# Mixture of experts around a channel-mixing block: the expert-pair loops written out, register values loaded singly

## The chip, the cores and the metric

The kernel runs on one core of a Trainium2 chip. The metric is the device time of one execution in microseconds (us): 458.3 us is the median of three runs of the kernel before (456.66 to 459.73). Six parts of the core matter here. TensorE (PE) multiplies matrices; its weight loads are recorded apart (PEld). VectorE (DVE) and ScalarE (ACT) work elementwise. GpSimd (POOL) issues the gathers and scatters. SyncE (SP) issues the plain transfers. Each engine has a sequencer that takes that engine's instructions in their order: it waits for semaphores, runs register operations and branches, and passes the rest on to the engine.

## The reference

The input x has 1,024 tokens of 256 channels. Three residual steps follow each other, with a layer norm ahead of each:

```python
x = x + 0.5 * ffn(layernorm(x))
x = x + attn(layernorm(x))      # projections, sigmoid gates, channel mix
x = x + 0.5 * ffn(layernorm(x))
```

`ffn` is a mixture of 32 experts with one shared expert. For each token a router chooses the four experts with the highest scores, and gives each a weight:

```python
logits = flat @ router_w.T
scores = sqrt(softplus(logits))
_, idx = top_k(scores + expert_bias, 4)
topv = take_along_axis(scores, idx, axis=1)
topv = topv / (topv.sum(-1, keepdims=True) + 1e-20)
# an expert, and the shared one:
g, u = clip(x @ wg.T, -7, 7), clip(x @ wu.T, -7, 7)
y = silu(g) * u @ wd.T          # 256 -> 2 x 128 -> 256
```

Everything is computed in float32.

## The kernel before, in words

The same mixture code is built twice, for f = 0 and f = 1 (`mixture(f)` in each engine's program), with the attention stage between.

**Slots, tiles, pairs.** Four choices of 1,024 tokens make 4,096 slots, sorted by expert and cut into 32 tiles of 128 slots (`ST`). An expert's slots may begin or end inside a tile, so the work is a list of 63 pairs (`NPAIR` = 32 + 32 - 1), each an expert with a tile; along the list either the expert or the tile moves on by one. Which it is depends on the data. VectorE therefore writes two tables to SBUF during each mixture, `e_tab` with the expert number of every pair (from column 2 on) and `t_tab` with its tile number (from column 1 on).

**One pair.** The four engines pass a pair on by semaphores:

- ScalarE copies the pair's token tile, already transposed, from `xsT_all` to one of two buffers `xsT` (`copy_x`, L807). The tile number is a register value.
- TensorE multiplies it by the expert's gate and up weights (`gate_up`, L554: four weight loads and four matmuls). The expert number is a register value and picks the weights in SBUF.
- VectorE clips the product (L1140), ScalarE takes the Silu (L815), VectorE multiplies the halves and leaves out slots that the expert doesn't own (`gate`, L1146).
- TensorE transposes the result (`turn_hid`, L563), ScalarE copies it out of PSUM (`copy_hid`, L811), TensorE multiplies it by the expert's down weights (`down`, L568), with the expert number in a register again.
- VectorE adds the product to the tile's row of outputs `y_all` (`add_y`, L1160). The tile number is a register value.

TensorE's order inside the loop interleaves pairs: hidden transposition of pair j, gate-and-up of pair j + 2, down of pair j. In the first part it also transposes a token tile per pair (`turn_x`, L538), which GpSimd has gathered from memory (L394). From pair 32 on GpSimd scatters a finished output tile per pair to memory (L402), after the y addition that it waits for.

**The loops.** `pairs(at, count, ...)` issues `count` pairs. Each engine runs 4 pairs peeled (`PEELED`), then rounds of 8 (`UNROLL`) in a hardware loop (`Fori`), then the last three. TensorE and ScalarE have two loops, three rounds with token tiles and four without; VectorE has one of seven. At the top of every round an engine loads all the register values of that round in one instruction: TensorE twelve expert numbers (`experts_of`, L546), ScalarE eight tile numbers (L800), VectorE twelve (L1150). The peeled pairs load eight, four and eight; the last three pairs load eight on TensorE and four on VectorE; four are loaded ahead of the first pair on TensorE and ScalarE. Semaphore values inside a loop depend on the round, so they are computed in registers (`pe.lower_val`, `due`).

**Other queues.** SP loads the expert weights of groups of eight, and later the attention weights, paced by the count of y additions. After the last scatter of a mixture it reads the outputs back by token, and VectorE and GpSimd combine them with the router's weights.

Of the kernel before, what the change touches and what calls it, by code (L numbers as in the profile page):

```python
# [25 lines left out]
ST = SLOTS // P  # L26


NPAIR = ST + E - 1
# [4 lines left out]
GROUP, PIECE = 8, 2  # L34
GROUP_DONE = 16 * 2 * (GROUP // PIECE)
PEELED = 4
TURN_ROUNDS = (ST - 4 - PEELED) // UNROLL
ROUNDS = (NPAIR - 3 - PEELED) // UNROLL

# [37 lines left out]
def macaron_block(nc, x, router, bias, wgu, wd, vecs, wsq, wkey, wval, out):  # L77
# [8 lines left out]
    with ExitStack() as ctx:  # L86
# [87 lines left out]
        y_all = cut(ST, D)  # L174
        cursor[0] = D
        xsT_all = cut(ST, KD, P)
# [264 lines left out]
        def _(pe):  # L441
# [40 lines left out]
            def mixture(f):  # L482
# [66 lines left out]

                def gate_up(j, u, e):  # L550

                    due = pe.lower_val(j + (base + 1))
                    for k in range(KD):
                        mm = pe.matmul(bank[2 + u][:, 0:2 * I], xsT[:, u, k, :], w_gu[:, bass.ds(e, 1), k, :],  # L554
                                       start=(k == 0), stop=(k == KD - 1))
                        if k == 0:

                            mm.wait_op(xsT_copied, due, "sem-ge")
                    mm.then_inc(gu_done, 1)

                def turn_hid(j, u):
# [2 lines left out]

                def down(j, u, e):

                    due = pe.lower_val(j + (base + 1))
                    pe.matmul(bank[5 + u][:, 0:D], hidT[:, u, :], w_d[:, bass.ds(e, 1), :], start=True, stop=True) \  # L568
                        .wait_op(hidT_copied, due, "sem-ge").then_inc(y_done, 1)

                def pairs(at, count, turn):

                    e = experts_of(at, count + 4)
                    for v in range(count):
                        turn_hid(at + v, v % 2)
                        if turn is not None:
                            turn_x(v, v % XRING, turn + 16 * (v // XRING))
                        gate_up(at + (v + 2), v % 2, e[4 + v])
                        down(at + v, v % 2, e[2 + v])

                def shared_down(f, b):

# [7 lines left out]

                    pe.wait_ge(experts_in, 2 * GROUP_DONE)
                pe.wait_ge(pairs_ready, f + 1)
                e = experts_of(0, 4)

                pe.wait_ge(sh_clipped, 2 * (f + 1))
                warm(36)
                turn_x(0, 0, nth(0))
                gate_up(0, 0, e[2])
# [3 lines left out]
                gate_up(1, 1, e[3])  # L602
# [12 lines left out]
                gate_up(last, last % 2, e[4])  # L615
                down(last - 2, last % 2, e[2])
                for j in range(last - 1, NPAIR):
                    turn_hid(j, j % 2)
                    if j < last:
                        shared_down(f, 0)  # L620
                    down(j, j % 2, e[j - last + 4])
                for b in range(1, 4):
                    shared_down(f, b)

# [117 lines left out]
        def _(act):  # L742
# [37 lines left out]
            def mixture(f):  # L780
                base = f * NPAIR
                act.wait_ge(cnt_done, f + 1)
                nc.scalar.copy(cnt_rep[:], bank[6][0:E, 0:P]).then_inc(cnt_copied, 1)

                act.wait_ge(tile_1h_ready, f + 1)
                for t in range(NT):
                    nc.scalar.activation(tile_n[:, t, :, 0:ST], tile_1h[:, t], ACT.Copy, scale=token_no[:, t:t + 1]).then_inc(tile_n_ready, 1)
                for k in range(K):
                    ins = nc.scalar.activation(tile_n[:, :, k, ST:2 * ST], tile_1h[:, :, k, :], ACT.Copy, scale=float(k))
                ins.then_inc(tile_k_ready, 1)  # L790
                for half in range(2):
                    act.wait_ge(sh_clipped, 2 * f + half + 1)
                    nc.scalar.activation(sh_g[:, half, :], sh_g[:, half, :], ACT.Silu).then_inc(sh_silu, 1)

                def keep_x(s, u):
                    act.wait_ge(xs_turned, s + (f * ST + 1))
                    nc.scalar.copy(xsT_all[:, bass.ds(s, 1)], bank[u][:, 0:D].rearrange("p (a k c) -> p a k c", a=1, k=KD)).then_inc(xsT_kept, 1)  # L797

                def tiles_of(at, count):
                    return nc.values_load_multi_w_load_instructions(  # L800
                        t_tab[0:1, bass.ds(at, count)], engines=(mybir.EngineType.Activation,), min_val=0, max_val=ST - 1,
                        skip_runtime_bounds_check_because="a tile's number is a count of at most ST - 1 boundaries")[1]

                def copy_x(kept, u, t):
# [12 lines left out]
                def pairs(at, count, keep):  # L817

                    t = tiles_of(at + 4, count)
                    for v in range(count):  # L820
                        copy_hid(at + v, v % 2)
                        if keep:
                            keep_x(at + (v + 4), v % 2)
                        copy_x(at + (f * ST + v + 4) if keep else ST * (f + 1), (v + 1) % 2, t[v])
# [5 lines left out]
                t = tiles_of(0, 4)  # L830

                act.wait_ge(xs_turned, f * ST + 1)
                nc.scalar.copy(xsT[:, 0], bank[0][:, 0:D].rearrange("p (k c) -> p k c", k=KD)).then_inc(xsT_copied, 1)
                keep_x(0, 0)
                keep_x(1, 1)
                for j in range(2):
                    keep_x(2 + j, j)
                    copy_x(f * ST + j + 2, 1 - j, t[2 + j])
# [4 lines left out]
                with act.Fori(TURN_ROUNDS, ROUNDS) as i:  # L843
# [123 lines left out]
        def _(dve):  # L967
# [105 lines left out]
            def mixture(f):  # L1073
# [92 lines left out]

                def pairs(at, count, first=False):

                    t = tiles_of(at, count + 4)
                    for v in range(count):  # L1170
                        clip(at + (v + 2), v % 2)
                        add_y(at + v, v % 2, t[1 + v], first and v == 0)
# [6 lines left out]
                t = tiles_of(last - 2, 4)  # L1179
                clip(last, last % 2)  # L1180
                add_y(last - 2, last % 2, t[1])
                gate(last, last % 2)
                add_y(last - 1, (last - 1) % 2, t[2])
                add_y(last, last % 2, t[3])

                for b in range(4):
                    dve.wait_ge(sh_y_done, 4 * f + b + 1)
# [196 lines left out]
```

## Time and profile before

| | value |
|---|---|
| median of 3 runs | 458.3 us |
| the profiled execution's own time | 459.1 us |
| its span, first to last instruction | 457.4 us |
| mean granted TensorE clock | 0.938 |
| PE busy | 381.5 us (83%) |
| DVE busy | 297.0 us (65%) |
| ACT busy | 204.9 us (45%) |
| POOL busy | 185.1 us (40%) |
| chain that ended last | PE 65%, DVE 16%, ACT 6%, DMA 5%, issue 5%, POOL 2% |

All views are of one profiled execution. The page gives totals; the chain of waits follows the work that ended last back to what released it; the list of waits adds up the idle time of each engine by what ended it. "issue" is idle time in which the engine waited for nothing that the profile shows. A PEldq row is an instruction of TensorE's sequencer; it isn't counted as busy time. Weight loads and matmuls of one product are merged into one row of the timeline ("x4"). Matmuls overlap, so the length of a matmul row is not the step from one product to the next; that is read from the starts.

### The profile page before, as it was taken

Reading aid. Unit: us, or ns where it says so; the run is one execution under the profiler, and the core shown is the slowest. Engines: PE = TensorE matmul, PEld = TensorE weight load, DVE = VectorE, ACT = ScalarE, POOL = GpSimd, SP = SyncE. Lnnn points to the kernel's source line nnn. Section 1 sums busy time; section 2 is a strip of 40 time slices with the busy share of each in tenths; the row PEclk is TensorE's granted clock in tenths of the full one; section 3 lists DMA queues with packets and bytes.
Section 4 is the critical chain, followed back from the end, with each engine's and each line's share of the span. In section 5 each row is a group of like instructions: output and inputs, shape, how many; then the busy total and the mean of one; then the engine's idle time right before and its main releaser. Section 6 shows DMA issues by size and latency. Waiting matters only on the chain.

```text
span 457.4 us, 7966 instructions
## 1 busy us (share of the span) xinstructions
PE 381.5 (83%) x2302; PEld 298.5 (65%) x2303; DVE 297.0 (65%) x793; ACT 204.9 (45%) x603; POOL 185.1 (40%) x207
## 2 busy tenths in 40 slices
PE   6988899999999509786999999878799999999900
PEld 6677688877778408354568657748687887777700
DVE  5389466667787488986026405558666677777747
ACT  2405566655555015538423435234366665545221
POOL 4037655504666326560002000125765522656634
PEclk9898999999999958998899999988999999999965
DMA  7964495531222371000000100010232210222285
GB/s 252 405 238 183 145 305 168 185 118 57 80 85 87 127 245 55 1 1 0 0 0 1 46 1 0 11 37 1 82 91 71 80 46 22 82 86 86 93 290 169
DMA packets 25562, 46.14 MB, mean 101 GB/s; under 512 B 3648, under 2 KB 16064, under 8 KB 25536
## 3 DMA queue, kind: packets, MB, share of 16 engines
q1 hardware_dynamic: 19392, 29.03, 18.8%
q0 software_dynamic: 6144, 16.79, 11.0%
q8 instruction: 14, 0.23, 0.2%
q14 instruction: 12, 0.10, 0.1%
HBM read 34.27 MB, written 11.53 MB: 100 GB/s over the span
## 4 chain that ended last, share of the span: by engine, by line
PE 65%; DVE 16%; ACT 6%; DMA 5%; issue 5%; POOL 2%; SPq 0%; DVEq 0%; ACTq 0%; POOLq 0%
PE bank L554 24%; PE bank L568 12%; PE bank L669 6%; PE bank L676 5%; DVE x_tok L1202 5%; PE bank L563 4%; PE bank L447 3%; PE bank L648 3%; PE bank L538 3%; DMA arena<-y_rows 3%; DVE arena L1226 2%; DVE bn L982 2%; PE bank L468 2%; DMA y_rows<-arena,y_row 1%; ACT nT L752 1%
## 5 line engine op out<-in xcount | busy, mean ns | idle before, releaser
L554 PE MATMUL bank<-w_gu,arena 128*128 x504 | 131.0, 382 | 3.5 <-ACT arena L807 2.6
L554 PEld LDWEIGHTS bank<-w_gu,arena 128*128 128x128 f32 x504 | 85.9, 190 | 15.1 <-ACT arena L807 3.5
L402 POOL DMA_INDIRECT y_rows<-arena,y_row x64 | 62.2, 973 | 62.7 <-DVE arena L1160 59.9
L394 POOL DMA_INDIRECT arena<-n_rows,x_row x64 | 62.3, 974 | 43.6 <-PE bank L538 36.2
L1160 DVE SCALAR_TENSOR_TENSOR arena<-arena,again,bank 128x256 f32 x126 | 60.5, 480 | 25.7 <-PE bank L568 24.5
L1140 DVE TENSOR_SCALAR arena<-bank 128x256 f32<-128x256 f32 x126 | 53.5, 424 | 35.2 <-PE bank L554 33.1
L568 PE MATMUL bank<-w_d,arena 128*128 x252 | 75.4, 381 | 0.7 <-ACT arena L811 0.7
L815 ACT ACTIVATE arena<-arena 128x128 f32<-128x128 f32 x126 | 39.0, 310 | 75.7 <-DVE arena L1140 75.7
L447 PE MATMUL bank<-upper,ones 128*128 128x128 bf16 x564 | 42.2, 240 | 20.9 <-DVE var_eps L1220 15.6
L375 POOL TENSOR_TENSOR rstd<-var_eps,neg_half 128x4 f32<-128x4 f32 (+1 forms) x11 | 11.6, 1062 | 105.4 <-DVE var_eps L995 91.9
L568 PEld LDWEIGHTS bank<-w_d,arena 128*128 128x128 f32 x252 | 47.4, 190 | 8.4 <-ACT arena L811 2.0
L447 PEld LDWEIGHTS bank<-upper,ones 128*128 128x128 bf16 x564 | 38.4, 109 | 21.7 <-DVE var_eps L1220 16.0
L807 ACT COPY arena<-arena 128x256 f32 x124 | 50.6, 408 | 0.0
L1146 DVE SCALAR_TENSOR_TENSOR arena<-arena,owned 128x128 f32<-128x128 f32 x126 | 43.7, 347 | 5.1 <-ACT arena L815 4.7
L563 PE MATMUL bank<-ident,arena 128*128 128x128 f32 x126 | 35.1, 279 | 9.4 <-issue 9.4
L811 ACT COPY arena<-bank 128x128 f32<-128x128 f32 x126 | 31.6, 251 | 12.6 <-PE bank L563 12.6
L1202 DVE SCALAR_TENSOR_TENSOR x_tok<-arena,prob,x_tok 128x256 f32<-128x256 f32 x48 | 28.3, 627 | 12.0 <-DMA arena<-y_rows 11.4
L563 PEld LDWEIGHTS bank<-ident,arena 128*128 128x128 f32 x126 | 17.6, 140 | 19.3 <-issue 14.5
L676 PE MATMUL bank<-w_val,arena 128*128 128x256 f32 x128 | 28.1, 379 | 0.0
L669 PE MATMUL bank<-arena,w_key 128*128 128x512 f32 x64 | 27.8, 592 | 0.0
L676 PEld LDWEIGHTS bank<-w_val,arena 128*128 128x128 f32 x128 | 24.2, 190 | 3.7 <-issue 0.5
L797 ACT COPY arena<-bank 128x256 f32 (+1 forms) x64 | 23.8, 374 | 5.4 <-PE bank L538 5.4
(158 smaller groups left out, 476.2 us busy)
## 6 DMA issues: line engine op xcount, KB each, us to landing
w_gu<-in_wgu SPq DMA_DIRECT2D x16, 512.0 KB
arena<-y_rows SPq DMA_DIRECT2D x16, 512.0 KB, 6.1
w_d<-in_wd SPq DMA_DIRECT2D x16, 256.0 KB
n_rows<-n_tok SPq DMA_DIRECT2D x4, 512.0 KB, 5.9
w_sq<-in_wsq SPq DMA_DIRECT2D x5, 256.0 KB
x_tok<-in_x SPq DMA_DIRECT2D x2, 512.0 KB, 4.0
arena<-n_rows,x_row POOLq DMA_INDIRECT x64, 2.8
w_key<-in_wkey SPq DMA_DIRECT2D x2, 512.0 KB
```

The source lines that it names most:

```text
L394: nc.gpsimd.indirect_dma_start(out=xs[:, s % XRING, :], out_offset=None, in_=n_dram, in_offset=bass.IndirectOffsetOnAxis(ap=x_row[:, s:s + ...
L402: nc.gpsimd.indirect_dma_start(out=y_dram, out_offset=bass.IndirectOffsetOnAxis(ap=y_row[:, s:s + 1], axis=0), in_=y_all[:, s, :], in_offs ...
L447: pe.matmul(bank[b][:, 0:P], ones[:], upper[:], start=True, stop=True)
L554: mm = pe.matmul(bank[2 + u][:, 0:2 * I], xsT[:, u, k, :], w_gu[:, bass.ds(e, 1), k, :], start=(k == 0), stop=(k == KD - 1))
L563: pe.transpose(bank[4][:, 0:P], hid[:, u, :], ident[:]).then_inc(hid_turned, 1)
L568: pe.matmul(bank[5 + u][:, 0:D], hidT[:, u, :], w_d[:, bass.ds(e, 1), :], start=True, stop=True) \
L669: mm = pe.matmul(bank[KEY_BANKS[n % 4]][:], w_key[:, k, b * P:(b + 1) * P], xc[:, 1, k, :], start=(k == 0), stop=(k == KD - 1))
L676: mm = pe.matmul(bank[b0 + t // 2][:, t % 2 * D:(t % 2 + 1) * D], kkT[:, c, t * P:(t + 1) * P], w_val[:, c, :], start=(c == 0), stop=(c == ...
L807: nc.scalar.copy(xsT[:, u:u + 1], xsT_all[:, bass.ds(t, 1)]).then_inc(xsT_copied, 1)
L1140: nc.vector.tensor_scalar(guc[:, u, :], bank[2 + u][:, 0:2 * I], -ALPHA, ALPHA, ALU.max, ALU.min).then_inc(clipped, 1)
L1160: nc.vector.scalar_tensor_tensor(out=y_t, in0=y_t, scalar=again[:, bass.ds(j, 1)], in1=bank[5 + u][:, 0:D], op0=ALU.mult, op1=ALU.add).the ...
L1202: ins = nc.vector.scalar_tensor_tensor(out=x_tok[:, t, :], in0=outputs, scalar=prob[:, t, k:k + 1], in1=x_tok[:, t, :], op0=ALU.mult, op1= ...
```

## The change

All loops over pairs become Python loops, so that all 63 pairs of each mixture are written out on TensorE, ScalarE and VectorE, each instruction with its own constants. Semaphore values are constants then. Register values are loaded one at a time (`CHUNK = 1`): each engine asks for a pair's number where it is used, and a small dictionary loads it if it isn't there. TensorE's load stands between the transposition(s) and the gate-and-up product of the same step, and the value is kept (`recent`) until the down product two steps later. ScalarE's load stands between the wait for the kept tile and `copy_x`. VectorE's stands after the clip, ahead of the waits of `add_y`. The core of the diff:

```diff
+CHUNK = 1
@@ TensorE
                 def gate_up(j, u, e):
-                    due = pe.lower_val(j + (base + 1))
...
-                            mm.wait_op(xsT_copied, due, "sem-ge")
+                            mm.wait_op(xsT_copied, j + base + 1, "sem-ge")
...
+                numbers = {}
+
+                def expert(j):
+
+                    if j not in numbers:
+                        first = j // CHUNK * CHUNK
+                        values = experts_of(first + 2, min(CHUNK, NPAIR - first))
+                        numbers.clear()
+                        numbers.update({first + n: value for n, value in enumerate(values)})
+                    return numbers[j]
+
+                recent = {}
+
+                def expert_of(j):
+
+                    recent[j] = expert(j)
+                    recent.pop(j - 3, None)
+                    return recent[j]
 
                 def pairs(at, count, turn):
 
-                    e = experts_of(at, count + 4)
                     for v in range(count):
                         turn_hid(at + v, v % 2)
                         if turn is not None:
                             turn_x(v, v % XRING, turn + 16 * (v // XRING))
-                        gate_up(at + (v + 2), v % 2, e[4 + v])
-                        down(at + v, v % 2, e[2 + v])
+                        gate_up(at + (v + 2), v % 2, expert_of(at + v + 2))
+                        down(at + v, v % 2, recent[at + v])
...
-                with pe.Fori(0, TURN_ROUNDS) as i:
+                for i in range(TURN_ROUNDS):
 
                     pe.wait_ge(experts_in, i * GROUP_DONE + 2 * GROUP_DONE)
...
-                with pe.Fori(TURN_ROUNDS, ROUNDS) as i:
+                for i in range(TURN_ROUNDS, ROUNDS):
                     pairs(i * UNROLL + PEELED, UNROLL, None)
                 last = NPAIR - 1
-                e = experts_of(last - 2, 8)
@@ ScalarE
                 def copy_x(kept, u, t):
 
                     act.wait_ge(xsT_kept, kept)
-                    nc.scalar.copy(xsT[:, u:u + 1], xsT_all[:, bass.ds(t, 1)]).then_inc(xsT_copied, 1)
+                    nc.scalar.copy(xsT[:, u:u + 1], xsT_all[:, bass.ds(tile(t), 1)]).then_inc(xsT_copied, 1)
...
-                    t = tiles_of(at + 4, count)
...
-                with act.Fori(0, TURN_ROUNDS) as i:
+                for i in range(TURN_ROUNDS):
@@ VectorE
-                def add_y(j, u, t, first=False):
+                def add_y(j, u, first=False):
 
-                    y_t = y_all[:, bass.ds(t, 1), :].rearrange("p a d -> p (a d)")
+                    y_t = y_all[:, bass.ds(tile(j), 1), :].rearrange("p a d -> p (a d)")
                     if not first:
                         dve.wait_ge(y_added, j + base)
                     dve.wait_ge(y_done, j + (base + 1))
...
-                    t = tiles_of(at, count + 4)
...
-                with dve.Fori(0, ROUNDS) as i:
+                for i in range(ROUNDS):
                     pairs(i * UNROLL + PEELED, UNROLL)
```

`tile(j)` on ScalarE and VectorE is written like `expert(j)`, over `t_tab`.

## Rows read from the trace of the kernel before

**Rows 1.** The page: span, the larger instruction queue (packets, MB, share), and one kind of DMA issue.

```profile
span 457.4 us, 7966 instructions
...
q8 instruction: 14, 0.23, 0.2%
...
arena<-n_rows,x_row POOLq DMA_INDIRECT x64, 2.8
```

**Rows 2.** Busy time by stretch: bounds, length, each engine's busy time, clock, DMA.

```profile
46.80:149.00 102.20, 96.23 (x492) 80.34 (x493) 72.03 (x184) 57.58 (x217) 53.48 (x56) 1.00 0.41 137
```

**Rows 3.** The chain of waits in order of time: start us, us, what.

```profile
53.21 0.87 PE bank L554 x4
...
60.32 0.86 PE bank L554 x4
...
70.07 0.86 PE bank L554 x4
...
113.89 0.86 PE bank L554 x4
...
122.33 0.86 PE bank L554 x4
...
148.89 0.95 PE bank L554 x4
...
331.96 0.86 PE bank L554 x4
...
427.50 0.95 PE bank L554 x4
```

**Rows 4.** The list of waits: engine, line, released by: us, times, longest us.

```profile
PEld bank L563 <- issue: 14.5, 14, 1.3
```

**Rows 5.** TensorE's register loads and address operations, by stretch: count, ns min/median/max, times.

```profile
L546 PEldq TENSOR_LOAD <-e_tab x1: 338/338/338, 321.5 to 321.5; - x1
...
L546 PEldq TENSOR_LOAD <-e_tab x4: 848/854/859, 57.1 to 98.4; - x4
...
L546 PEldq TENSOR_LOAD <-e_tab x1: 772/772/772, 147.8 to 147.8; - x1
...
L546 PEldq TENSOR_LOAD <-e_tab x3: 1002/1015/1076, 110.8 to 135.7; - x3
...
L554 PEldq FUSED_REGOPS  x140: 46/46/51, 44.3 to 427.3; - x140
```

**Rows 6.** Timeline, late pairs: start us, us, engine, line, operation.

```profile
124.45 0.14 PEld L563 LDWEIGHTS bank<-ident,arena 128*128 128x128 f32 x1 [1.22 <-issue]
...
124.59 0.73 PEld L554 LDWEIGHTS bank<-w_gu,arena 128*128 128x128 f32 x4
...
126.96 0.59 PE L568 MATMUL bank<-w_d,arena 128*128 x2
...
127.20 0.14 PEld L563 LDWEIGHTS bank<-ident,arena 128*128 128x128 f32 x1
...
127.40 0.73 PEld L554 LDWEIGHTS bank<-w_gu,arena 128*128 128x128 f32 x4
...
127.80 0.48 DVE L1160 SCALAR_TENSOR_TENSOR arena<-arena,again,bank 128x256 f32 x1 [0.21 <-PE bank L568]
...
128.37 0.59 PE L568 MATMUL bank<-w_d,arena 128*128 x2
...
128.56 0.97 POOL L402 DMA_INDIRECT y_rows<-arena,y_row  x1 [0.52 <-DVE arena L1160]
...
128.60 0.14 PEld L563 LDWEIGHTS bank<-ident,arena 128*128 128x128 f32 x1
```

**Rows 7.** Timeline, an early pair.

```profile
55.12 0.35 DVE L1146 SCALAR_TENSOR_TENSOR arena<-arena,owned 128x128 f32<-128x128 f32 x1
...
56.19 0.73 PEld L554 LDWEIGHTS bank<-w_gu,arena 128*128 128x128 f32 x4
```

**Rows 8.** Timeline, ScalarE's token copy in a late pair.

```profile
127.98 0.41 ACT L807 COPY arena<-arena 128x256 f32 x1
```

More of the change, by code:

```diff
@@ L565, in down @@
                 def down(j, u, e):
-                    due = pe.lower_val(j + (base + 1))
                     pe.matmul(bank[5 + u][:, 0:D], hidT[:, u, :], w_d[:, bass.ds(e, 1), :], start=True, stop=True) \
-                        .wait_op(hidT_copied, due, "sem-ge").then_inc(y_done, 1)
+                        .wait_op(hidT_copied, j + base + 1, "sem-ge").then_inc(y_done, 1)
+                numbers = {}
[11 more added lines that the diff above has]
+                    return recent[j]
                 def pairs(at, count, turn):
-                    e = experts_of(at, count + 4)
                     for v in range(count):
@@ L592, in mixture @@
                 pe.wait_ge(pairs_ready, f + 1)
-                e = experts_of(0, 4)
                 pe.wait_ge(sh_clipped, 2 * (f + 1))
@@ L597, in mixture @@
                 turn_x(0, 0, nth(0))
-                gate_up(0, 0, e[2])
+                gate_up(0, 0, expert_of(0))
                 turn_x(1, 1, nth(1))
@@ L601, in mixture @@
                 turn_x(2, 2, nth(2))
-                gate_up(1, 1, e[3])
+                gate_up(1, 1, expert_of(1))
                 pe.wait_ge(xsT_kept, f * ST + 2)
@@ L605, in mixture @@
                 pairs(0, PEELED, nth(4))
-                with pe.Fori(0, TURN_ROUNDS) as i:
+                for i in range(TURN_ROUNDS):
                     pe.wait_ge(experts_in, i * GROUP_DONE + 2 * GROUP_DONE)
                     pairs(i * UNROLL + PEELED, UNROLL, i * (16 * UNROLL // XRING) + nth(4 + PEELED))
-                with pe.Fori(TURN_ROUNDS, ROUNDS) as i:
+                for i in range(TURN_ROUNDS, ROUNDS):
                     pairs(i * UNROLL + PEELED, UNROLL, None)
                 last = NPAIR - 1
-                e = experts_of(last - 2, 8)
                 turn_hid(last - 2, last % 2)
-                gate_up(last, last % 2, e[4])
-                down(last - 2, last % 2, e[2])
+                gate_up(last, last % 2, expert_of(last))
+                down(last - 2, last % 2, recent[last - 2])
                 for j in range(last - 1, NPAIR):
@@ L620, in mixture @@
                         shared_down(f, 0)
-                    down(j, j % 2, e[j - last + 4])
+                    down(j, j % 2, recent[j])
                 for b in range(1, 4):
@@ L802, in tiles_of, with tile @@
                         skip_runtime_bounds_check_because="a tile's number is a count of at most ST - 1 boundaries")[1]
+                numbers = {}
+                def tile(j):
+                    if j not in numbers:
+                        first = j // CHUNK * CHUNK
+                        values = tiles_of(first + 1, min(CHUNK, NPAIR - first))
+                        numbers.clear()
+                        numbers.update({first + n: value for n, value in enumerate(values)})
+                    return numbers[j]
                 def copy_x(kept, u, t):
                     act.wait_ge(xsT_kept, kept)
-                    nc.scalar.copy(xsT[:, u:u + 1], xsT_all[:, bass.ds(t, 1)]).then_inc(xsT_copied, 1)
+                    nc.scalar.copy(xsT[:, u:u + 1], xsT_all[:, bass.ds(tile(t), 1)]).then_inc(xsT_copied, 1)
                 def copy_hid(j, u):
@@ L823, in pairs @@
                             keep_x(at + (v + 4), v % 2)
-                        copy_x(at + (f * ST + v + 4) if keep else ST * (f + 1), (v + 1) % 2, t[v])
+                        copy_x(at + (f * ST + v + 4) if keep else ST * (f + 1), (v + 1) % 2, at + v + 3)
                         silu(at + (v + 2), v % 2)
@@ L829, in mixture @@
                 act.wait_ge(pairs_ready, f + 1)
-                t = tiles_of(0, 4)
                 act.wait_ge(xs_turned, f * ST + 1)
@@ L837, in mixture @@
                     keep_x(2 + j, j)
-                    copy_x(f * ST + j + 2, 1 - j, t[2 + j])
+                    copy_x(f * ST + j + 2, 1 - j, j + 1)
                     silu(j, j)
                 pairs(0, PEELED, True)
-                with act.Fori(0, TURN_ROUNDS) as i:
+                for i in range(TURN_ROUNDS):
                     pairs(i * UNROLL + PEELED, UNROLL, True)
-                with act.Fori(TURN_ROUNDS, ROUNDS) as i:
+                for i in range(TURN_ROUNDS, ROUNDS):
                     pairs(i * UNROLL + PEELED, UNROLL, False)
@@ L1152, in tiles_of, with tile @@
                         skip_runtime_bounds_check_because="a tile's number is a count of at most ST - 1 boundaries")[1]
-                def add_y(j, u, t, first=False):
-                    y_t = y_all[:, bass.ds(t, 1), :].rearrange("p a d -> p (a d)")
+                numbers = {}
+                def tile(j):
+                    if j not in numbers:
+                        first = j // CHUNK * CHUNK
+                        values = tiles_of(first + 1, min(CHUNK, NPAIR - first))
+                        numbers.clear()
+                        numbers.update({first + n: value for n, value in enumerate(values)})
+                    return numbers[j]
+                def add_y(j, u, first=False):
+                    y_t = y_all[:, bass.ds(tile(j), 1), :].rearrange("p a d -> p (a d)")
                     if not first:
@@ L1167, in pairs @@
                 def pairs(at, count, first=False):
-                    t = tiles_of(at, count + 4)
                     for v in range(count):
                         clip(at + (v + 2), v % 2)
-                        add_y(at + v, v % 2, t[1 + v], first and v == 0)
+                        add_y(at + v, v % 2, first and v == 0)
                         gate(at + (v + 2), v % 2)
                 pairs(0, PEELED, f == 0)
-                with dve.Fori(0, ROUNDS) as i:
+                for i in range(ROUNDS):
                     pairs(i * UNROLL + PEELED, UNROLL)
                 last = NPAIR - 1
-                t = tiles_of(last - 2, 4)
                 clip(last, last % 2)
-                add_y(last - 2, last % 2, t[1])
+                add_y(last - 2, last % 2)
                 gate(last, last % 2)
-                add_y(last - 1, (last - 1) % 2, t[2])
-                add_y(last, last % 2, t[3])
+                add_y(last - 1, (last - 1) % 2)
+                add_y(last, last % 2)
                 for b in range(4):
```

## The prediction

> **What bounds the kernel now.** I read the busy time by stage first, then the chain of waits in order of time, then what TensorE was waiting for, and last single instructions in the timeline. The program runs the expert mixture twice; from the first gate-and-up product to the last, each takes about 102 us of the 457.4 us span [rows 1 to 3]. In the first of them TensorE is busy 96 of 102 us at a granted clock of 1.00, the 2.4 GHz level [rows 2], so what counts is the few microseconds in which it is not.
>
> The chain of waits says where those are. It enters the gate-and-up product (L554) once a pair. While token tiles are still turned (pairs up to number 29) the step is (70.07 - 60.32)/6 = 1.625 us, afterwards (122.33 - 113.89)/6 = 1.407 us [rows 3]. These steps are the matmuls' own time, with no gap. At steady steps, the way from pair 3 (53.21) to pair 62 (148.89) would be 26 x 1.625 + 33 x 1.407 = 88.7 us; it is 95.7 us [rows 3]. In the second mixture it is 427.50 - 331.96 = 95.5 us [rows 3]. So 7.0 + 6.8 = 13.8 us are lost, and the list of waits says to whom: the transposition at the top of each loop round (L563) stood idle 14 times for "issue", up to 1.3 us, 14.5 us in all by the weight loads' record [rows 4]. Nothing in data is late there; the sequencer is. It adds, branches, then reads twelve expert numbers from SBUF in one instruction of 848 to 859 ns, or 1,002 to 1,076 ns late in the stage [rows 5].
>
> **The change, part by part.**
>
> *Removed: the rounds.* Eight boundaries per mixture (peeled pairs to loop 1, three rounds, four rounds, the last pairs) lose branch, induction arithmetic and the long load: **-13.8 us**. The long loads of VectorE and ScalarE sit in the shadow of the same stall, so they give nothing more. Due values become constants; their register operations disappear with no stall of their own to give back.
>
> *Added: one load per pair on three engines, some 375 in all.* The trace has no single-value load. On TensorE four values took 338 ns and twelve 854 ns where nothing disturbs: 64 ns a value and 80 ns fixed, so one value is 145 ns by that line [rows 5]. In the later part of the stage the same loads are longer: eight values 772 ns (the line says 596), twelve 1,015 ns, so 160 to 180 ns more whatever the length [rows 5]. GpSimd's scatter of finished rows (L402) runs then, starting within 0.05 us of the transposition (128.56 and 128.60) [rows 6], so every single-value load after about pair 33 meets it. Bounds there: 0.08 us (the fixed part alone) and 0.35 us (145 ns, all of the extra and a little more; four values undisturbed took 338 ns). I take 0.21 us, between 145 ns and 145 + 180 ns, nearer the lower, because a short load meets only part of what a long one meets.
>
> Whether this shows depends on what is queued behind it. On TensorE the load stands after the transposition(s) and ahead of the gate-and-up product, which cannot be issued before it.
>
> - *Early pairs (27 per mixture, beside the first three).* The gate (L1146) ends at 55.12 + 0.35 = 55.47, which releases the sequencer, but the engine starts that pair's gate-and-up weights only at 56.19, having older matmuls and the token transpositions to do [rows 7]. The 0.7 us in between hold a load of 0.21 us, its 0.06 us hand-over and the address operation of 46 ns [rows 5]: cost **0**, and up to about 0.45 us of load.
> - *Late pairs (33 per mixture).* Here the cover is nearly gone. The sequencer is held at the transposition's wait until the gate is done; the transposition starts at 127.20 and the gate-and-up weights at 127.40 [rows 6]. After a stall, when only the sequencer counted, the same step took 124.59 - 124.45 = 0.14 us [rows 6], so 0.06 us is slack. Now the loop of dependencies that could take over: a down product (126.96) leads over the y addition (127.80), the gate behind it and the hidden transposition of the pair after next (128.60): 1.64 us [rows 6]. From there to the gate-and-up weights it is 0.15 us plus the load (hand-over 0.06, address 0.046, dispatch 0.05); from those weights to that pair's down product 128.37 - 127.40 = 0.97 us [rows 6]. VectorE saves about 0.02 us of register work ahead of its addition. Two pairs thus take at least 1.64 + 0.15 + 0.97 - 0.02 + load = 2.74 us + load, where the matmuls alone need 2 x 1.407 = 2.81. With 0.21 us a pair takes 1.475 us, 0.068 us more: 66 x 0.068 = **+4.5 us**. With 0.08 us it is +0.2 us, with 0.145 us +2.3 us, with 0.35 us +9.1 us.
>
> *ScalarE's load* stands ahead of the token copy L807, behind it the Silu. The copy ends at 127.98 + 0.41 = 128.39, and is wanted by the gate-and-up weights one pair after 127.40, at 128.81 [rows 6, 8]: 0.4 us of cover for 0.21 + 0.06 us. *VectorE's load* is issued right after the clip, ahead of the wait for the down product; that addition waits for TensorE anyway, from the down product at 126.96 to 127.80 [rows 6]. Both **0**; if the cover went, each would add its excess over 0.4 us to every pair. At the start of each mixture, before the pipeline is full, TensorE does wait for ScalarE's copies, and I charge two exposed loads of 0.21 + 0.06 us per mixture: **+0.5 us** for both.
>
> *Moved past queues.* No transfer is added, and SP's and GpSimd's programs are untouched. Their waits on the y additions are merely met earlier in the early part.
>
> **Sum** against the profiled run's own 459.1 us (457.4 span and 1.7 around it): 459.1 - 13.8 + 4.5 + 0.5 = 450.3 us. That run lies 0.8 us above the median of 458.3, so I say **450.0 us**.
>
> A load of four values that took 338 ns [rows 5] speaks against any floor near 0.6 us. The Trainium skill (DMA: Bandwidth & Descriptors, section "Latency and other measured facts") puts a floor of about 600 ns under a tensor_load and says that the compiler unrolls by four to spread it, a rule against loading one value at a time; by that figure the outcome would be that of rival C.
>
> **Rivals.**
>
> *A. The load hides.* If a single value costs 0.08 to 0.1 us, or the sequencer gets ahead of the engine, late pairs stay at about 1.41 us: 459.1 - 13.8 + 0.2 + 0.5 = 446 us. For: the undisturbed fixed part is 80 ns [rows 5]. Against: the load comes just as the scatter starts. Chance 0.18.
>
> *B. The scatter's full price.* Each load late in the stage pays the whole extra, 0.35 us: 459.1 - 13.8 + 9.1 + 0.5 = 455 us, within 1% of before. For: the extra was the same for eight values as for twelve, as a single held read would make it [rows 5]. Against: a short load may be over before the scatter's rows move. Chance 0.17.
>
> *C. Slower: a floor under every load.* If one value takes about as long as the eight values did late in the stage (772 ns), or 0.6 us, the load ahead of L554 decides every pair, and VectorE's cover of about 0.4 us fails too. At 0.6 us a late pair takes (2.74 + 0.6 + 0.2)/2 = 1.77 us, +24 us, and an early one about 1.75 us instead of 1.625, +7 us: 477 us. It breaks even where 66 late pairs give back 13.3 us, 0.20 us each, at a load of about 0.44 us. Against: four values took 338 ns [rows 5]. The skill's rule named above would act so. Chance 0.05.
>
> *D. Slower by code fetches.* Written out, 40 more of 63 pairs per mixture are code that is fetched instead of repeated. The larger instruction queue, which I take for TensorE's, moved 14 blocks [rows 1] for the code as it was; in proportion about six more come. Held for 2.8 us each, as an indirect transfer takes to land [rows 1], they cost 17 us and give about 467 us. Against: the straight-line attention stage shows no idle of that size. Chance 0.05.
>
> **How the numbers follow.** Forecast (a late step of 1.43 to 1.51 us, 447 to 453 us): 0.55; A 0.18, B 0.17, C 0.05, D 0.05. A change of 1% (4.6 us) is about what measurements of this kernel tell from none. Forecast and A lie below 453.7 us: faster 0.73. B is within 1%: 0.17. C and D: slower 0.10. The range runs from A's 446 less 1 us for the spread of the runs to the upper bound of the load's price, B's 455, and leaves C, D and the part of B above it out: 445 to 455.5 us.
>
> **What would show it.** In the changed profile, TensorE's register loads should number 126; "issue" idle ahead of L563 once a round should be gone; early steps stay 1.625 us; late steps show 1.43 to 1.51 us with a gap ahead of L554, not of L563. A load of 0.1 us or a late step of 1.41 us is A; 0.3 us or more is B; early steps above 1.7 us are C; lone gaps of microseconds beside instruction transfers are D. The forecast is wrong at its root if the idle at L563 came from the branch's refill rather than from the loads it holds, and comes back in straight-line code.

## The result, and the profile after

The changed kernel takes **454.3 us** (median of 14 runs, 453.2 to 457.2) against 458.1 us for the kernel before (14 runs): a ratio of 0.9925 [0.9906, 0.9944] (95% interval), 3.8 us less. That is a gain, as the interval excludes none, but one under the 1% that the prediction took as the limit of what can be told. The profiled execution took 454.0 us with a span of 452.1 us. The forecast was 450.0 us; its range held the time, its own case did not. A late pair cost twice what the sum charged.

The page, first what answers to [rows 1], then the groups of the two lines where the sequencer's time shows (columns: line, engine, operation, count | busy us, mean ns | idle just before, and what ended most of it):

```profile
span 452.1 us, 7663 instructions
...
q8 instruction: 20, 0.33, 0.3%
...
L554 PEld LDWEIGHTS bank<-w_gu,arena 128*128 128x128 f32 x504 | 86.1, 191 | 26.4 <-issue 12.6
...
L563 PE MATMUL bank<-ident,arena 128*128 128x128 f32 x126 | 34.5, 274 | 0.0
```

The list of waits, which answers to [rows 4]:

```profile
PEld bank L554 <- issue: 12.6, 52, 0.5
```

Before, "issue" stood at L563, 14 times, up to 1.3 us. That entry is gone. In its place the gate-and-up product L554 waits for "issue" 52 times, never over 0.5 us. A few long holes became many short ones, one line further on.

The chain of waits, first mixture then second (start us, us, what): pair 3, pair 29 (the last early one), pair 62 of each. It answers to [rows 3]:

```profile
53.50 0.87 PE bank L554 x4
...
96.08 0.87 PE bank L554 x4
...
146.79 1.04 PE bank L554 x4
...
329.27 0.86 PE bank L554 x4
...
371.52 0.86 PE bank L554 x4
...
422.62 0.88 PE bank L554 x4
```

The 26 early steps take 42.58 and 42.25 us, 1.638 and 1.625 us each. The 33 late ones take 50.71 and 51.10 us, 1.537 and 1.548 us each, where the matmuls need 1.407 [rows 3]. From pair 3 to pair 62 it is 93.3 us twice, against 95.7 and 95.5 before: 2.4 and 2.2 us gained where 7.0 and 6.8 were to be had.

Nearly all of the gain is early. Pair 29 of each mixture in the kernel before:

```profile
97.69 0.87 PE bank L554 x4
...
376.38 0.87 PE bank L554 x4
```

With [rows 3] the early steps took 44.5 and 44.4 us before, so 1.9 and 2.2 us more than now; the late ones took 51.2 and 51.1 us, 0.5 us more and the same. In the late pairs the single loads cost what the rounds had cost.

TensorE's register loads (count: ns min/median/max, first and last start): the whole span, the first mixture's early stretch and its late one, the second mixture's late one.

```profile
L547 PEldq TENSOR_LOAD <-e_tab x126: 295/303/563, 43.5 to 421.9; - x126
...
L547 PEldq TENSOR_LOAD <-e_tab x27: 295/300/311, 54.3 to 96.8; - x27
...
L547 PEldq TENSOR_LOAD <-e_tab x27: 301/386/464, 105.9 to 146.2; - x27
...
L547 PEldq TENSOR_LOAD <-e_tab x33: 298/306/563, 372.2 to 421.9; - x33
```

One value costs 0.30 us in the early stretch, not 0.145. In the late stretch some loads are longer, up to 0.56 us: in the first mixture more than half of them, so that the median is 0.39 us, in the second fewer, with a median of 0.31. The mean of the late loads is 0.36 and 0.35 us. The timeline of two late pairs shows it at work (start us, us, engine, line, operation, idle before it and releaser):

```profile
126.21 0.14 PEld L563 LDWEIGHTS bank<-ident,arena 128*128 128x128 f32 x1
...
126.55 0.73 PEld L554 LDWEIGHTS bank<-w_gu,arena 128*128 128x128 f32 x4 [0.20 <-issue]
...
127.56 0.97 POOL L403 DMA_INDIRECT y_rows<-arena,y_row  x1 [0.54 <-DVE arena L1193]
...
127.74 0.14 PEld L563 LDWEIGHTS bank<-ident,arena 128*128 128x128 f32 x1
...
128.16 0.73 PEld L554 LDWEIGHTS bank<-w_gu,arena 128*128 128x128 f32 x4 [0.28 <-issue]
```

Where [rows 6] have 127.20 to 127.40, 0.20 us from the transposition to the gate-and-up weights, it is now 0.34 and 0.42 us. The weights wait for their address.

### The profile page after: what moved, and what is told of

The parts are those of the page before. It is cut to its first block, busy times and chain, and to the rows that moved or that the text cites. A ratio compares the mean times of both kernels' runs of the same rounds, so it can differ in the third digit from the quotient of the medians.

```text
span 452.1 us, 7663 instructions
## 1 busy us (share of the span) xinstructions
PE 384.8 (85%) x2302; PEld 298.1 (66%) x2302; DVE 295.0 (65%) x792; ACT 212.1 (47%) x602; POOL 186.0 (41%) x207
## 4 chain that ended last, share of the span: by engine, by line
PE 67%; DVE 16%; DMA 6%; ACT 5%; issue 3%; POOL 2%; SPq 0%; DVEq 0%; ACTq 0%; POOLq 0%
PE bank L554 26%; PE bank L567 12%; PE bank L683 6%; PE bank L690 6%; DVE x_tok L1233 4%; PE bank L662 4%; PE bank L563 3%; PE bank L539 3%; DMA arena<-y_rows 3%; PE bank L448 2%; DVE bn L1004 2%; PE bank L469 1%; DVE arena L1257 1%; DMA arena<-n_rows,x_row 1%; POOL arena L395 1%
## 5 line engine op out<-in xcount | busy, mean ns | idle before, releaser
L554 PE MATMUL bank<-w_gu,arena 128*128 x504 | 136.7, 394 | 4.2 <-ACT arena L832 2.8
L554 PEld LDWEIGHTS bank<-w_gu,arena 128*128 128x128 f32 x504 | 86.1, 191 | 26.4 <-issue 12.6
L1162 DVE TENSOR_SCALAR arena<-bank 128x256 f32<-128x256 f32 x126 | 53.5, 425 | 31.0 <-PE bank L554 29.1
L1233 DVE SCALAR_TENSOR_TENSOR x_tok<-arena,prob,x_tok 128x256 f32<-128x256 f32 x48 | 26.9, 595 | 12.9 <-DMA arena<-y_rows 12.3
L563 PE MATMUL bank<-ident,arena 128*128 128x128 f32 x126 | 34.5, 274 | 0.0
L811 ACT COPY arena<-bank 128x256 f32<-128x256 f32 x64 | 24.0, 376 | 6.6 <-PE bank L539 6.6
L539 PE MATMUL bank<-ident,arena 128*128 128x128 f32 x128 | 25.0, 278 | 1.5 <-DMA arena<-n_rows,x_row 1.5
```

The lines of the kernel that those rows point to most:

```text
L563: pe.transpose(bank[4][:, 0:P], hid[:, u, :], ident[:]).then_inc(hid_turned, 1)
L1162: nc.vector.tensor_scalar(guc[:, u, :], bank[2 + u][:, 0:2 * I], -ALPHA, ALPHA, ALU.max, ALU.min).then_inc(clipped, 1)
L1233: ins = nc.vector.scalar_tensor_tensor(out=x_tok[:, t, :], in0=outputs, scalar=prob[:, t, k:k + 1], in1=x_tok[:, t, :], op0=ALU.mult, op1= ...
```

## The experiments

The theory after the result: a single load has a price of its own of 0.30 us, the scatter adds to it, and it costs 0.13 to 0.14 us a late pair only because it stands where TensorE's sequencer has no slack. Rivals: ScalarE's or VectorE's load is what costs; the price is one of a read, whatever its count; the scatter makes most of it; written-out code itself costs something.

For the comparison, the mean steps of both mixtures in each trace, worked out from the starts of the gate-and-up products (early: pairs 3 to 29; late: pairs 29 to 62), the median time, and its ratio to the kernel before, measured beside it (458.1 us for the changed kernel, 457.6 or 457.5 for the others):

| kernel | early step us | late step us | time us | ratio |
|---|---|---|---|---|
| before | 1.71 | 1.55 | 458.1 | |
| changed | 1.64, 1.63 | 1.54, 1.55 | 454.3 | 0.9925 [0.9906, 0.9944] |
| e1, load moved behind gate-and-up | 1.63 | 1.41, 1.42 | 445.4 | 0.9734 [0.9710, 0.9758] |
| e2, groups of four | 1.92, 1.91 | 1.81 | 489.6 | 1.0676 [1.0651, 1.0702] |
| e3, written out, long loads | 1.64, 1.63 | 1.48, 1.46 | 447.6 | 0.9785 [0.9761, 0.9809] |
| e5, aligned groups of four | 1.64, 1.63 | 1.51 | 452.5 | 0.9882 [0.9860, 0.9905] |
| e6, each number loaded twice | 1.73, 1.71 | 1.71, 1.74 | 470.9 | 1.0285 [1.0258, 1.0312] |
| e7, scatters held back | 1.64, 1.63 | 1.51, 1.52 | 531.9, one run | |

### e1: TensorE's load moved behind the gate-and-up product

```diff
-                        gate_up(at + (v + 2), v % 2, expert_of(at + v + 2))
+                        gate_up(at + (v + 2), v % 2, recent[at + v + 2])
+                        expert_of(at + v + 3)
                         down(at + v, v % 2, recent[at + v])
...
```

(The first two pairs and the last are adapted to it.)

> The changed kernel, with TensorE's single load for the next pair issued between this pair's gate-and-up and down products instead of just ahead of the gate-and-up that needs it; ScalarE's and VectorE's loads stay. Theory (TensorE's load lies on the dependency loop of the late pairs, the other two are covered): late steps return from 1.54 to about 1.41 us, some 9 us less than the changed kernel, about 445 us. Rival 1 (VectorE's or ScalarE's loads hold the late pairs up): late steps stay near 1.5 us, 452 to 455 us. Rival 2 (written-out code itself costs the time): no change, about 454 us.

445.4 us, 8.9 us under the changed kernel and 12.2 us under the one before, measured beside it: the best version of all. From the chain of waits of the first mixture, pairs 3, 29 and 62:

```profile
53.48 0.86 PE bank L554 x4
...
95.84 0.87 PE bank L554 x4
...
142.38 0.86 PE bank L554 x4
```

The late step is (142.38 - 95.84)/33 = 1.410 us, the matmuls' own. The loads in the first mixture's late stretch, on TensorE, VectorE and ScalarE:

```profile
L547 PEldq TENSOR_LOAD <-e_tab x25: 297/307/553, 106.9 to 140.9; - x25
...
L1174 DVEq TENSOR_LOAD <-t_tab x26: 300/478/558, 106.6 to 141.9; - x26
...
L816 ACTq TENSOR_LOAD <-t_tab x26: 272/278/504, 105.7 to 141.0; - x26
```

TensorE still loads 126 values at 0.30 us, now while the matmuls just issued run. And VectorE's loads are longer than in the changed kernel (478 ns; there 304 in the median of its late stretch) with no step longer for it. So the loads of VectorE and ScalarE are covered, as the prediction had it, and the whole cost of the late pairs hangs on where one instruction stands in TensorE's order. The timeline shows the hole closed:

```profile
127.90 0.14 PEld L563 LDWEIGHTS bank<-ident,arena 128*128 128x128 f32 x1 [0.18 <-DVE arena L1170]
...
127.99 0.73 PEld L554 LDWEIGHTS bank<-w_gu,arena 128*128 128x128 f32 x4
```

### e2: groups of four values

```diff
-CHUNK = 1
+CHUNK = 4
```

> The changed kernel with four numbers per load (CHUNK = 4) on all three engines, at the same places. Theory (a load of one value costs about as much as one of four, 0.30 to 0.34 us, and on TensorE it is exposed in the late pairs): the late stage pays 8 loads of 0.34 to 0.45 us per mixture instead of 33 of 0.30 to 0.42, so 3 to 7 us less than the changed kernel: 447 to 451 us. Rival (price in proportion to the values, so the loads' total stays): 454 us. Rival 2 (written-out code costs the time): 454 us.

489.6 us: both expectations missed by far. The early stretch, TensorE, VectorE, ScalarE:

```profile
L547 PEldq TENSOR_LOAD <-e_tab x6: 998/1000/1009, 54.5 to 92.4; - x6
...
L1172 DVEq TENSOR_LOAD <-t_tab x6: 964/966/1203, 52.3 to 90.4; - x6
...
L814 ACTq TENSOR_LOAD <-t_tab x6: 910/917/925, 53.1 to 91.2; - x6
```

From the list of waits, the token copy behind ScalarE's load:

```profile
ACT arena L832 <- issue: 18.7, 30, 0.7
```

Four values took 1.0 us here and 338 ns in the kernel before [rows 5]. So a count alone doesn't fix the price, and the line that the prediction drew through two counts meant something else than it seemed. At 0.9 us ScalarE's load shows at its own engine too, 18.7 us in 30 waits of the copy behind it. Each fourth step was 2.6 us early and 2.8 to 3.0 us late; how much of that each engine's load makes was not separated.

### e3: written out, with the long loads of before

```diff
-                with pe.Fori(0, TURN_ROUNDS) as i:
+                for i in range(0, TURN_ROUNDS):
...
-                    due = pe.lower_val(j + (base + 1))
+                    due = j + base + 1
```

(The other loops and due values likewise; twelve, eight and twelve values a round, as before.)

> The kernel before with its loops written out and constant semaphore values, but with the loads of twelve and eight values left at the top of each round: the first half of the change alone. Theory (the round's stall was mostly the long load): the loads still take 0.85 to 1.0 us and only the branch and its arithmetic go, about 0.3 us in 14 rounds: 453 to 455 us. Rival (the stall was the branch and its refill): the loads hide, 444 to 447 us.

447.6 us, 10.0 us under the kernel before, measured beside it: close to the rival's 444 to 447, not the theory's 453 to 455. TensorE's loads, early and late:

```profile
L546 PEldq TENSOR_LOAD <-e_tab x4: 845/849/852, 56.2 to 95.7; - x4
...
L546 PEldq TENSOR_LOAD <-e_tab x3: 1021/1027/1097, 107.6 to 131.3; - x3
```

They are as long as in [rows 5], yet an early round boundary makes a step of 1.67 to 1.70 us instead of 1.625. In late rounds the chain of waits shows the boundary's step and the one behind it:

```profile
119.00 0.87 PE bank L554 x4
...
120.86 0.95 PE bank L554 x4
...
122.35 0.87 PE bank L554 x4
...
123.75 0.87 PE bank L554 x4
```

1.86 and 1.49 us, 0.54 us over two steady ones. The first of them is TensorE's load: it runs from 119.47 to 120.50, the transposition behind it starts at 120.53, and VectorE's load begins only at 120.80.

In the loop of before the same loads, with the branch and the register arithmetic in front, made stalls of up to 1.3 us [rows 4]. TensorE's own instructions at the end of a late round, in the trace of before:

```profile
L610 PEldq FUSED_REGOPS  x8: 68/70/78, 98.2 to 414.1; - x8
...
L610 PEldq COMPARE_BRANCH  x8: 76/208/209, 110.4 to 426.2; - x8
```

From the first of the loop's own instructions to the start of the load it is 0.45 to 0.71 us at twelve boundaries and 0.23 us at the two where the second loop ends, 6.8 us in all. From pair 3 to pair 62 it is 91.4 and 90.5 us in e3's trace, at most 4.5 us over twice 88.7, where before it was 13.8. So about two thirds of the 13.8 us, 9.3 us, went with the loop's own work, which had used up the load's cover. The 6.8 us on TensorE are most of that; the rest, register arithmetic on three engines, was not assigned. Writing the loops out alone gives about 10 us; the single loads, put where they are, then give back 454.3 - 447.6 = 6.7 us.

### e4: a ladder of loads, first attempt

```diff
                 pe.wait_ge(sh_clipped, 2 * (f + 1))
+                for count in (1, 2, 3, 4, 5, 6, 7, 8, 9, 12):
+                    experts_of(2, count)
                 warm(36)
```

> The changed kernel with ten more loads on TensorE ahead of each mixture's first pair, of 1, 2, 3, 4, 5, 6, 7, 8, 9 and 12 values, whose results are not used; it measures the price of a load by its length where no scatter runs. Theory (values come in groups of four, each group about 0.26 to 0.30 us): 0.30 us for one to four, about 0.56 to 0.60 for five to eight, about 0.82 to 0.86 for nine to twelve. Rival (the prediction's line of 80 ns and 64 ns a value, disturbed in the changed kernel by something else): 0.15 us for one, 0.27 for three, 0.40 for five.

Nothing was measured: the trace holds 126 loads, as many as the changed kernel's, with the same median of 303 ns. The ten loads, whose values nothing uses, are not in the program that ran. It took 455.9 us in its one run, as the changed kernel does. e8 repeats it with a use for each.

### e8: the ladder again, each load used

```diff
+                if f == 1:
+                    for at, count in ((4, 1), (5, 1), (4, 2), (5, 2), (4, 3), (4, 4), (5, 4), (6, 4), (4, 5), (4, 6), (4, 8), (6, 8)):
+                        e = experts_of(at, count)[-1]
+                        pe.matmul(bank[7][:, 0:P], ident[:], w_gu[:, bass.ds(e, 1), 0, 0:P], start=True, stop=True)
                 warm(36)
```

> The changed kernel with twelve more loads on TensorE ahead of the second mixture's first pair, each followed by a small product that uses its last value (its result is overwritten): from column 4 one to six and eight values, from column 5 one, two and four, from column 6 four and eight. Theory (a read fetches one value, or four at once where they begin at a multiple of four columns): one value 0.30 us at either column, four from column 4 0.34, four from columns 5 and 6 about 1.0, eight from column 4 about 0.59, eight from column 6 more than that. Rival (the price follows the count alone): four values 0.34 us and eight 0.59 us wherever they begin.

TensorE's loads in the order of the diff, each found by its start; the pair in the diff is the first table column and the count:

```profile
L547 PEldq TENSOR_LOAD <-e_tab x1: 311/311/311, 320.5 to 320.5; - x1
L547 PEldq TENSOR_LOAD <-e_tab x1: 303/303/303, 321.0 to 321.0; - x1
L547 PEldq TENSOR_LOAD <-e_tab x1: 537/537/537, 321.5 to 321.5; - x1
...
L547 PEldq TENSOR_LOAD <-e_tab x1: 770/770/770, 323.0 to 323.0; - x1
L547 PEldq TENSOR_LOAD <-e_tab x1: 344/344/344, 324.0 to 324.0; - x1
L547 PEldq TENSOR_LOAD <-e_tab x1: 1005/1005/1005, 324.5 to 324.5; - x1
...
L547 PEldq TENSOR_LOAD <-e_tab x1: 618/618/618, 326.9 to 326.9; - x1
...
L547 PEldq TENSOR_LOAD <-e_tab x1: 598/598/598, 328.8 to 328.8; - x1
L547 PEldq TENSOR_LOAD <-e_tab x1: 1940/1940/1940, 329.6 to 329.6; - x1
```

One value 303 to 311 ns, two 537, three 770: some 233 ns for each further one. But four from column 4 take 344 ns, eight from there 598, while four from column 5 take 1,005 and eight from column 6 take 1,940. Five from column 4 take 618, as four and one would. By these prices, in a load that begins at a multiple of four columns each four 4-byte values are read at once and what is left over one by one. In a load that begins elsewhere all are read one by one, even an aligned four inside it: 1,940 ns is one value and seven further ones. Every load of the kernel before began at a multiple of four and counted four, eight or twelve, hence 338, 590 and 854 ns: 338 for the first four and some 258 for each further four. e2's groups began at column 4n + 2 on TensorE and 4n + 1 on the other two. That count alone sets the price is out.

The Trainium skill (Runtime: NRT & Kernel Launch, section "Instruction fetch mechanics") gives about 200 ns a register for the load instruction of this name, even in bulk. The page describes it as filling registers from HBM, the memory of the device; here they are filled from SBUF. The unaligned loads, 233 ns a value, lie near it; aligned groups, 344 ns for four, do not, and there the measurement decides.

### e5: groups of four that begin at a multiple of four

```diff
-                        first = j // CHUNK * CHUNK
-                        values = experts_of(first + 2, min(CHUNK, NPAIR - first))
+                        first = (j + 2) // 4 * 4 - 2
+                        values = experts_of(first + 2, 4)
```

(ScalarE and VectorE likewise, with their table's offset of 1.)

> As the kernel with four numbers per load, but each group of four begins at a table column that is a multiple of four (16 bytes); the first group holds two numbers of pairs on TensorE and three on the others. Theory (one aligned group of four is read at once, and a group that is not aligned value by value): TensorE's loads take 0.34 us instead of 1.00, in the late stage 0.34 to 0.45, every fourth late step is lengthened by at most 0.3 us, 446 to 450 us. Rival (four values cost 1.0 us in written-out code wherever they begin): as the kernel with four per load, about 489 us.

452.5 us: e2's 489.6 is gone with a shift by two columns, so alignment is shown a second time. The expected 446 to 450 was missed by 2.5 us. TensorE's loads, early and late:

```profile
L547 PEldq TENSOR_LOAD <-e_tab x7: 328/332/336, 56.7 to 95.9; - x7
...
L547 PEldq TENSOR_LOAD <-e_tab x7: 332/539/553, 107.6 to 144.1; - x7
```

In the early stretch they cost what was expected. Late ones cost 0.54 us in the median, 0.2 us more, and each makes its step some 0.35 us and the next one 0.1 us longer. That is a saving only because it happens at every fourth pair.

### e6: each number loaded twice

```diff
-                    recent[j] = expert(j)
+                    recent[j] = experts_of(j + 2, 1)[0]
                     recent.pop(j - 3, None)
-                    return recent[j]
+                    return expert(j)
```

> The changed kernel with TensorE's number loaded twice at the same place ahead of the gate-and-up product, once for it and once for the down product two steps later. Theory (the load is on the loop of dependencies over two pairs, so a late step grows by half of what a load adds): late steps 1.68 to 1.75 us instead of 1.54, early steps up by at most 0.1 us, 463 to 472 us. Rival (the load only overlaps a wait and something else sets the late step): late steps stay near 1.54, 454 us.

470.9 us, within the expected 463 to 472. A second load ahead of the same product adds 0.17 to 0.19 us to a late step and about 0.09 us to an early one:

```profile
L547 PEldq TENSOR_LOAD <-e_tab x252: 293/302/534, 43.6 to 440.2; - x126
```

So the cover of an early pair ends between one load (0.30 us, no cost) and two (0.61 us); the prediction's bound of "up to about 0.45 us" lies between.

### e7: the scatters held until the mixture's end

```diff
-                    pool.wait_ge(y_added, f * NPAIR + s + E)
+                    pool.wait_ge(y_added, (f + 1) * NPAIR)
```

> The changed kernel with GpSimd's scatters held until all pairs of their mixture are added up, so that none runs beside the pairs (the scatters themselves then stand at the end of each mixture and the whole becomes some 50 to 80 us longer; the late steps are what counts). Theory (the scatter's reads lengthen some of the loads): all of TensorE's loads take 0.30 us, the late step settles at (2.74 + 0.30)/2 = 1.50 to 1.52 us without the steps of 1.6. Rival (the longer loads come from the three engines' loads meeting each other): loads of 0.38 to 0.42 us and steps of 1.6 us remain.

Its total of 531.9 us says nothing, since the held scatters follow one another at the end. In the first mixture's late stretch, with none of them, TensorE's loads are:

```profile
L547 PEldq TENSOR_LOAD <-e_tab x26: 295/301/310, 106.4 to 144.2; - x26
```

301 ns as in the early stretch, and none above 310; late steps of 1.51 and 1.52 us instead of 1.54 and 1.55. The scatter's part of the cost is 0.03 us a step, some 0.9 us a mixture. The other 0.11 us a step is the undisturbed load. Holding the scatters takes away GpSimd's instruction, its reads of SBUF and its writes to memory at once; which of them lengthens the loads was not separated.

## Why the prediction was right or wrong

**Right: the bound and the size of what could be won.** The lost time was the sequencer's at L563, and written out it is gone: no idle at L563 is left, and early steps are back at 1.625 us. That all 13.8 us were to be had is shown by e1, whose way from pair 3 to pair 62 is 88.9 and 89.1 us, 0.6 us over twice 88.7. e3 adds what the prediction hadn't seen: the loads alone made at most a third of the loss, for without the loop's work in front they are almost wholly covered in early rounds. So of the sign that was to make the forecast wrong at its root, the first half was true for two thirds (the idle came from the loop's work more than from the loads), the second was not: it did not come back in straight-line code.

**Right: early pairs.** A load of 0.30 us costs nothing there.

**Right: the loop of dependencies.** (2.74 + load)/2 gives 1.52 us for 0.301 us (e7: 1.51 and 1.52), and 1.55 for 0.355 us, the mean of the late loads in the changed kernel (measured 1.54 and 1.55).

**Wrong: the price of one load.** The failed step is "64 ns a value and 80 ns fixed, so one value is 145 ns by that line". Both points of that line were aligned groups; 64 ns was a quarter of a read of four, and one value is a read by itself: 0.30 us where the sum took 0.145, and about 0.355 us late where it took 0.21. With (2.74 + load)/2 the term "late pairs" becomes 66 x 0.14 = +9.2 us instead of +4.5. Put into the same sum, with the 0.5 us for the starts: 459.1 - 13.8 + 9.2 + 0.5 = 455.0 us, and the profiled execution took 454.0. This term was 4.7 us too small, where the sum's 450.3 us missed by 3.7; the rest of the sum was 1.0 us too high. The row for four values undisturbed (338 ns), named beside the bound of 0.35 us, was the better guide: a load of one can hardly cost half of a load of four if the price is one of reads, and nothing in the rows excluded that. The range held the time by that bound alone.

**Wrong in reason, near in number: rival B.** Its 455 us came out, and its sign (0.3 us or more) showed, by luck: it put the size down to the scatter's whole extra of 160 to 180 ns on a load of 145 ns. e7 shows a load of 0.30 us with no scatter at all; beside the scatters the mean is some 0.05 us more. The cause is of rival C's kind, a floor under every load, at half of C's 0.6 us and below the 0.44 us from which it would have made the kernel slower. The Trainium skill (DMA: Bandwidth & Descriptors, section "Latency and other measured facts") puts that floor near 600 ns; for one value out of SBUF it was 0.30 us here, so the measurement decides. The same section of the Trainium skill says that the compiler unrolls by four to spread the floor; by the ladder that pays where the four begin at a multiple of four, at hardly more than the price of one.

**Right: ScalarE's and VectorE's loads at nothing**, shown by e1, where VectorE's grew to 0.48 us in the first mixture's late stretch and its steps stayed at 1.41. Their limit shows in e2, where 0.9 us on ScalarE left its copy waiting up to 0.7 us.

**Startup: +0.5 us was not seen.** From pair 62 of the first mixture to pair 3 of the second it was 331.96 - 148.89 = 183.1 us before [rows 3] and is 329.27 - 146.79 = 182.5 us. The first mixture's pair 3 came at 53.21 us before and at 53.50 now; over all these traces it lies between 52.5 and 53.5 us, so a term of this size can't be told.

**Rival D, code fetches.** The blocks of the larger instruction queue grew from 14 [rows 1] to 20, the six that were estimated, and there is no room for gaps of microseconds: e1, all written out, moves the same 20 blocks and runs its late pairs at 1.41 and 1.42 us. Rival A's 446 us is nearly e1's 445.4: what A asked of the load's size, its place gives.

## What to carry to other kernels

A register load holds up everything behind it on its sequencer, so place it behind the product that keeps the engine busy and one step ahead of its use; here that one moved line was worth more than twice the whole change (8.9 us to 3.8). Take values in aligned groups of four or singly, never in groups that start elsewhere. And before a line is drawn through two prices, ask what unit both points have in common: the price of one cannot be had from multiples of four.

## What the runs showed of the hardware

- A load of register values from SBUF: 0.30 us for one, 0.23 us for each further one read singly, 0.34 us for four that begin at a multiple of four columns and some 0.26 for each further such four; a group of four at another column costs 1.0 us (e8, TensorE; ScalarE's single loads take 0.28 us, VectorE's 0.30).
- The scatter lengthens some of the single loads that run beside it, TensorE's from 0.30 to 0.36 and 0.35 us in the mean of the two mixtures; held back, all took 0.30 (e7). The gathers of the early stretch left TensorE's singles at 295 to 311 ns. Aligned fours took 0.33 us early and 0.54 late (e5); that the scatter does this too is likely but was not tested. Which engine's loads are hit differs with their place: in e1's first mixture VectorE's had a median of 0.48 us and TensorE's 0.31, in the changed kernel's 0.30 and 0.39.
- The granted clock in the first mixture's pairs was 1.00, the 2.4 GHz level, before [rows 2] and after, and the second mixture's read the same in both traces, so no part of the difference there is the clock's:

```profile
53.34:97.00 43.66, 43.66 (x242) 37.90 (x241) 31.11 (x81) 30.01 (x108) 21.73 (x23) 1.00 0.70 224
97.00:146.70 49.70, 49.67 (x227) 38.48 (x226) 37.78 (x97) 27.77 (x96) 26.81 (x28) 1.00 0.20 72
```

(Bounds and length in us; busy time of PE, PEld, DVE, ACT and POOL; granted clock, DMA share, GB/s.) PE reads as busy 49.67 of 49.70 us in the late stretch, though each step there is 0.13 us too long: overlapped matmul records close over the gaps, and only the weight loads' record and the steps show them.
- In the changed kernel the first load of the first mixture took 0.47 to 0.55 us on each of the three engines, that of the second mixture 0.28 to 0.31. Why stays open.
